# Token numbers from ScalarE's queue alone, and new stage orders on TensorE, ScalarE, VectorE and GpSimd

### Which function is being tuned?

```python
# x (16,128,256), ctx (16,128,512), two masks of 128 rows
# wide layer (0 and 3)
q, k, v = x @ Wq, ctx @ Wk, ctx @ Wv          # 16 heads of 64
logits = einsum(q, k) * 64 ** -0.5
logits[..., :, token_indices_A] += -20 * (1 - mask_A)[:, None]   # set in a zero bias, B after A
logits[..., :, token_indices_B] += -20 * (1 - mask_B)[:, None]
x = softmax(logits) @ v @ Wo + bo + x
# grouped layer (1 and 2)
xn = rmsnorm(x) * norm_w
q, k, v = xn @ wq, ctx @ wk, ctx @ wv         # 16 query heads, 4 key/value heads of 16
x = x + softmax(q @ k / 4) @ v @ wo
```

### What was edited?

SyncE no longer issues two of the four small transfers of token numbers; ScalarE issues all four, ahead of the transfer of the masks. All four stage tables are rewritten: some stages stand elsewhere in the same engine's list, and some `round`, `prep`, `shift`, `exphi` and `expo` stages are moved to another engine. The arithmetic stays. The heads of the tables and the transfers are shown; the rest of the tables is cut.

```diff
 ORDER = {
     "pe": """
-        masks.0 query.0.0 bias.0 query.0.2 query.0.3 query.0.1 keys1.0.0 keys2.0.0 keys3.0.0 keys.0.0 keys1.0.1 keys2.0.1 keys3.0.1
-        keys.0.1 keys1.0.2 keys2.0.2 keys1.0.3 keys3.0.2 score.0.0.0 keys.0.2 vals1.0.0.0 keys2.0.3 shift.0.0.0 keys3.0.3 keys.0.3
...
+        masks.0 bias.0 query.0.0 query.0.1 query.0.2 query.0.3 keys1.0.0 keys2.0.0 keys3.0.0 keys1.0.1 keys2.0.1 keys.0.0
+        keys3.0.1 keys.0.1 keys1.0.2 keys2.0.2 keys3.0.2 keys.0.2 score.0.0.0 keys1.0.3 keys2.0.3 keys3.0.3 keys.0.3 vals1.0.0.0
...
     "act": """
-        query.0.0 query.0.2 round.4 bias.0 query.0.3 query.0.1 round.6 round.7 keys.0.0 keys.0.1 round.10 round.9 keys.0.2 round.11
...
+        query.0.0 query.0.1 round.4 bias.0 query.0.2 round.5 round.6 query.0.3 keys.0.0 round.7 keys.0.1 round.9 round.10 keys.0.2
...
     "dve": """
-        extras.c extras.0 extras.q extras.3 round.3 query.0.0 query.0.2 prep.4 round.5 prep.5 query.0.3 query.0.1 prep.6 keys.0.0
-        prep.7 round.8 keys.0.1 prep.8 score.0.0.0 keys.0.2 prep.9 prep.11 keys.0.3 score.0.0.1 expo.0.0.0.0 prep.15 expo.0.0.0.1
...
+        extras.c extras.q extras.0 extras.3 query.0.0 round.3 prep.3 query.0.1 prep.4 query.0.2 prep.5 prep.6 query.0.3 round.8
+        keys.0.1 keys.0.0 prep.8 score.0.0.0 keys.0.2 prep.10 keys.0.3 prep.9 score.0.0.1 prep.11 prep.14 round.15 vals.0.0.0
...
     "pool": """
-        prep.3 ones.0 ones.1 ones.3 prep.10 prep.12 front.0.1 prep.16 prep.13 prep.18 prep.20 expo.0.0.1.0 prep.21 expo.0.1.0.0
...
+        prep.7 prep.13 expo.0.0.0.0 ones.0 front.0.0 front.0.1 expo.0.0.1.1 prep.17 expo.0.1.0.1 expo.0.1.0.0 prep.16 prep.19
...
@@ -469,11 +469,6 @@
                     sp.dma_start(dst[:, :, 0:2 * P], src[:, :, 0:2 * P]).then_inc(first_units_loaded, 16)
                     sp.dma_start(dst[:, :, 2 * P:], src[:, :, 2 * P:]).then_inc(slot_loaded[slot(j)], 16)
-
-                    sp.wait_ge(pool_ready, TOKENS_CLEARED)
-                    for e in range(2):
-                        rows = slice(HALF * e + 2, HALF * e + 4)
-                        sp.dma_start(tokens[rows, :], token_ids).then_inc(tokens_loaded, 16)
                 else:
@@ -773,9 +768,8 @@
             act.wait_ge(pool_ready, TOKENS_CLEARED)
-            for e in range(2):
-                rows = slice(HALF * e, HALF * e + 2)
-                act.dma_start(tokens[rows, :], token_ids).then_inc(tokens_loaded, 16)
+            for first in (0, 2, HALF, HALF + 2):
+                act.dma_start(tokens[first:first + 2, :], token_ids).then_inc(tokens_loaded, 16)
             act.dma_start(mask_rows[:, :], masks).then_inc(masks_loaded, 16)
```

More of the change, by code:

```diff
@@ L68 @@
     "pe": """
-        masks.0 query.0.0 bias.0 query.0.2 query.0.3 query.0.1 keys1.0.0 keys2.0.0 keys3.0.0 keys.0.0 keys1.0.1 keys2.0.1 keys3.0.1
-        keys.0.1 keys1.0.2 keys2.0.2 keys1.0.3 keys3.0.2 score.0.0.0 keys.0.2 vals1.0.0.0 keys2.0.3 shift.0.0.0 keys3.0.3 keys.0.3
-        vals2.0.0.0 expo.0.0.0 vals1.0.1.1 score.0.0.1 vals1.0.1.0 vals3.0.0.0 vals2.0.1.1 vals3.0.1.1 shift.0.0.1 vals.0.0.0
-        vals.0.1.1 expo.0.0.1 vals2.0.1.0 score.0.1.0 vals3.0.1.0 vals1.0.0.1 mix.0.0.0.0 vals2.0.0.1 vals3.0.0.1 shift.0.1.0
@@ L73 @@
[L73 to L84, removed]
@@ L85 @@
-        mix.3.1.0.0 turno.3.0.3 proj0.3.0 mix.3.1.0.1 proj1.3.0 mix.3.1.1.0 turno.3.1.0 proj2.3.0 mix.3.1.1.1 proj.3.0 proj0.3.1
-        turno.3.1.2 turno.3.1.3 proj1.3.1 proj2.3.1 proj.3.1
+        masks.0 bias.0 query.0.0 query.0.1 query.0.2 query.0.3 keys1.0.0 keys2.0.0 keys3.0.0 keys1.0.1 keys2.0.1 keys.0.0
+        keys3.0.1 keys.0.1 keys1.0.2 keys2.0.2 keys3.0.2 keys.0.2 score.0.0.0 keys1.0.3 keys2.0.3 keys3.0.3 keys.0.3 vals1.0.0.0
+        shift.0.0.0 vals2.0.0.0 expo.0.0.0 score.0.0.1 vals3.0.0.0 vals1.0.1.0 vals1.0.1.1 vals2.0.1.1 shift.0.0.1 vals2.0.1.0
@@ new lines @@
+        vals.0.0.0 expo.0.0.1 score.0.1.0 vals3.0.1.0 vals.0.1.0 vals1.0.0.1 mix.0.0.0.0 vals3.0.1.1 vals2.0.0.1 vals3.0.0.1
+        mix.0.0.0.1 shift.0.1.0 vals.0.1.1 score.0.1.1 expo.0.1.0 vals.0.0.1 small.1 mix.0.0.1.0 shift.0.1.1 turno.0.0.0 small.2
+        mix.0.0.1.1 expo.0.1.1 turno.0.0.1 mix.0.1.0.0 proj0.0.0 proj1.0.0 mix.0.1.0.1 proj2.0.0 proj.0.0 mix.0.1.1.0 turno.0.1.0
+        mix.0.1.1.1 turnx.1.0 turno.0.1.1 proj0.0.1 query.1.0 proj1.0.1 proj2.0.1 score.1.0.0 proj.0.1 keys1.3.0 keys2.3.0
@@ new lines @@
+        shift.1.0.0 expo.1.0.0 score.1.0.1 keys3.3.0 turnx.1.1 keys.3.0 shift.1.0.1 expo.1.0.1 query.1.1 keys1.3.2 keys2.3.2
+        score.1.1.0 keys3.3.2 vals1.3.1.0 mix.1.0.0 shift.1.1.0 expo.1.1.0 score.1.1.1 vals2.3.1.0 mix.1.0.1 vals3.3.1.0 keys.3.2
+        shift.1.1.1 vals.3.1.0 turno.1.0.0 expo.1.1.1 mix.1.1.0 proj.1.0 keys1.3.3 keys2.3.3 keys3.3.3 mix.1.1.1 keys.3.3
+        turno.1.1.0 turnx.2.0 proj.1.1 query.2.0 vals1.3.0.0 vals2.3.0.0 score.2.0.1 turnx.2.1 vals3.3.0.0 vals.3.0.0 shift.2.0.1
@@ new lines @@
+        expo.2.0.1 score.2.0.0 query.2.1 vals1.3.1.1 vals2.3.1.1 shift.2.0.0 expo.2.0.0 score.2.1.0 vals3.3.1.1 vals1.3.0.1
+        mix.2.0.1 shift.2.1.0 vals.3.1.1 score.2.1.1 expo.2.1.0 mix.2.0.0 vals2.3.0.1 vals3.3.0.1 shift.2.1.1 turno.2.0.0
+        vals.3.0.1 expo.2.1.1 proj.2.0 keys1.3.1 mix.2.1.0 turnx.3.0 keys2.3.1 keys3.3.1 mix.2.1.1 keys.3.1 query.3.0.0
+        turno.2.1.0 query.3.0.1 score.3.0.0 proj.2.1 shift.3.0.0 turnx.3.1 expo.3.0.0 score.3.0.1 query.3.1.0 shift.3.0.1
+        mix.3.0.0.0 expo.3.0.1 score.3.1.0 query.3.1.1 mix.3.0.0.1 shift.3.1.0 expo.3.1.0 mix.3.0.1.0 score.3.1.1 turno.3.0.0
@@ L87 @@
+        mix.3.0.1.1 shift.3.1.1 expo.3.1.1 mix.3.1.0.0 turno.3.0.2 turno.3.0.3 proj0.3.0 mix.3.1.0.1 proj1.3.0 mix.3.1.1.0
+        turno.3.1.0 proj2.3.0 mix.3.1.1.1 proj.3.0 proj0.3.1 turno.3.1.2 turno.3.1.3 proj1.3.1 proj2.3.1 proj.3.1
     """,
     "act": """
-        query.0.0 query.0.2 round.4 bias.0 query.0.3 query.0.1 round.6 round.7 keys.0.0 keys.0.1 round.10 round.9 keys.0.2 round.11
-        shift.0.0.0 round.12 keys.0.3 expo.0.0.0.0 exphi.0.0.0.0 expo.0.0.0.1 round.15 exphi.0.0.0.1 round.13 round.14 round.16
@@ L91 @@
[L91 to L102, removed]
@@ L103 @@
-        turno.3.1.0 turno.3.1.2 turno.3.1.3
+        query.0.0 query.0.1 round.4 bias.0 query.0.2 round.5 round.6 query.0.3 keys.0.0 round.7 keys.0.1 round.9 round.10 keys.0.2
+        keys.0.3 shift.0.0.0 round.13 round.11 expo.0.0.0.0 expo.0.0.0.1 round.14 exphi.0.0.0.0 shift.0.0.1 vals.0.0.0
+        expo.0.0.1.0 round.12 round.16 round.17 expo.0.0.1.1 exphi.0.0.1.0 vals.0.1.0 exphi.0.0.1.1 shift.0.1.0 round.19
+        vals.0.1.1 round.21 vals.0.0.1 expo.0.1.0.0 round.22 exphi.0.1.0.1 expo.0.1.0.1 small.1 turno.0.0.0 round.24 small.2
@@ new lines @@
+        exphi.0.1.1.0 turno.0.0.1 expo.0.1.1.0 round.20 expo.0.1.1.1 exphi.0.1.1.1 front.1.0 turno.0.1.0 round.28 turnx.1.0
+        turno.0.1.1 query.1.0 round.26 round.25 front.1.1 shift.1.0.0 expo.1.0.0.0 expo.1.0.0.1 exphi.1.0.0.0 turnx.1.1
+        shift.1.0.1 keys.3.0 query.1.1 expo.1.0.1.0 expo.1.0.1.1 exphi.1.0.1.0 round.18 shift.1.1.0 expo.1.1.0.0 exphi.1.1.0.0
+        exphi.1.1.0.1 expo.1.1.0.1 shift.1.1.1 keys.3.2 turno.1.0.0 vals.3.1.0 expo.1.1.1.0 expo.1.1.1.1 exphi.1.1.1.0
+        exphi.1.1.1.1 front.2.0 keys.3.3 turno.1.1.0 turnx.2.0 round.30 front.2.1 query.2.0 turnx.2.1 round.27 shift.2.0.1
@@ new lines @@
+        vals.3.0.0 expo.2.0.1.0 expo.2.0.1.1 exphi.2.0.1.1 exphi.2.0.1.0 query.2.1 exphi.2.0.0.0 expo.2.0.0.0 exphi.2.0.0.1
+        expo.2.0.0.1 shift.2.1.0 vals.3.1.1 expo.2.1.0.0 expo.2.1.0.1 exphi.2.1.0.1 exphi.2.1.0.0 turno.2.0.0 vals.3.0.1
+        expo.2.1.1.0 exphi.2.1.1.0 exphi.2.1.1.1 expo.2.1.1.1 turnx.3.0 keys.3.1 query.3.0.0 turno.2.1.0 query.3.0.1 turnx.3.1
+        expo.3.0.0.0 exphi.3.0.0.0 expo.3.0.0.1 query.3.1.0 shift.3.0.1 exphi.3.0.1.1 exphi.3.0.1.0 expo.3.0.1.0 expo.3.0.1.1
@@ L104 @@
+        query.3.1.1 shift.3.1.0 expo.3.1.0.0 expo.3.1.0.1 exphi.3.1.0.1 exphi.3.1.0.0 turno.3.0.0 expo.3.1.1.0 expo.3.1.1.1
+        exphi.3.1.1.1 turno.3.0.3 turno.3.0.2 turno.3.1.0 turno.3.1.2 turno.3.1.3
     """,
     "dve": """
-        extras.c extras.0 extras.q extras.3 round.3 query.0.0 query.0.2 prep.4 round.5 prep.5 query.0.3 query.0.1 prep.6 keys.0.0
-        prep.7 round.8 keys.0.1 prep.8 score.0.0.0 keys.0.2 prep.9 prep.11 keys.0.3 score.0.0.1 expo.0.0.0.0 prep.15 expo.0.0.0.1
-        vals.0.0.0 prep.14 score.0.1.0 prep.17 shift.0.1.0 expo.0.0.1.1 mix.0.0.0.0 vals.0.1.1 score.0.1.1 mix.0.0.0.1 vals.0.0.1
@@ L109 @@
[L109 to L116, removed]
@@ L117 @@
-        turno.3.0.0 expo.3.1.0.1 mix.3.1.0.0 turno.3.0.2 mix.3.1.0.1 expo.3.1.1.1 mix.3.1.1.0 turno.3.0.3 turno.3.1.0 mix.3.1.1.1
-        proj.3.0 turno.3.1.2 turno.3.1.3 proj.3.1
+        extras.c extras.q extras.0 extras.3 query.0.0 round.3 prep.3 query.0.1 prep.4 query.0.2 prep.5 prep.6 query.0.3 round.8
+        keys.0.1 keys.0.0 prep.8 score.0.0.0 keys.0.2 prep.10 keys.0.3 prep.9 score.0.0.1 prep.11 prep.14 round.15 vals.0.0.0
```

(21 more changed lines are left out.)

### What does the profiler show before the change?

One profiled execution on the slowest core, in us unless ns is written; L12 is line 12 of the kernel. 1 busy time (PEld: TensorE's weight loads), 2 busy tenths in 40 slices (PEclk: granted clock), 3 DMA queues, 4 the chain that ended last, 5 costly groups with the idle time before them and its releaser, 6 DMA issues.

```text
span 137.7 us, 4091 instructions; the slowest of 8 cores (134.2 to 137.7 us)
## 1 busy us (share of the span) xinstructions
PE 123.1 (89%) x1646; PEld 93.7 (68%) x1646; DVE 100.5 (73%) x211; ACT 84.7 (62%) x165; POOL 72.9 (53%) x71
## 2 busy tenths in 40 slices
PE   0295999999999999979999998799999989999992
PEld 0154788876455699957886686456668958878871
DVE  1359797978778959675747777579998576878851
ACT  3001338556999899884588893556677237767510
POOL 6100530075469797989596595187486009183300
PEclk9999999999999999999999999999999999999999
DMA  4999999989999998000000000000000000000011
GB/s 125 157 309 314 296 361 295 314 265 341 311 352 259 265 325 284 20 0 0 5 2 5 0 5 0 0 0 5 2 7 0 5 0 5 0 5 0 5 38 38
DMA packets 5622, 16.25 MB, mean 118 GB/s; under 512 B 738, under 2 KB 1508, under 8 KB 5604
## 3 DMA queue, kind: packets, MB, share of 16 engines
q1 hardware_dynamic: 5592, 16.00, 38.0%
q10 hardware_dynamic: 12, 0.00, 0.0%
HBM read 15.73 MB, written 0.26 MB: 116 GB/s over the span
## 4 chain that ended last, share of the span: by engine, by line
PE 81%; DVE 7%; DMA 4%; issue 3%; ACT 2%; POOL 2%; SPq 0%; DVEq 0%; POOLq 0%; ACTq 0%
PE ring L496 39%; PE ring L761 9%; PE expo_bank L695 9%; PE ring L502 6%; PE mix_bank L742 4%; DMA tokens<-token_ids 4%; PE ring L751 3%; PE expo_bank L704 2%; PE mix_bank L731 2%; DVE shift_in_True L1008 2%; PE max_banks L675 2%; PE max_banks L659 2%; PE max_banks L668 1%; PE max_banks L662 1%; PE ring L596 1%
## 5 line engine op out<-in xcount | busy, mean ns | idle before, releaser
L1143 POOL TENSOR_TENSOR expo_lo<-expo,expo_hi 128x512 f16<-128x512 f32 x22 | 25.3, 1159 | 13.7 <-ACT expo_hi L866 13.1
L858 ACT ACTIVATE expo<-expo_bank 128x512 f32<-128x512 f32 x32 | 18.8, 602 | 9.0 <-PE expo_bank L704 9.0
L866 ACT ACTIVATE expo_hi<-expo_bank 128x512 f16<-128x512 f32 x30 | 18.0, 611 | 0.0
L496 PE MATMUL ring<-ctx_t_hi,w_k_hi 128*128 128x256 f16 x64 | 17.5, 273 | 0.0
L496 PE MATMUL ring<-ctx_t_lo,w_k_hi 128*128 128x256 f16 x64 | 17.4, 273 | 0.0
L496 PE MATMUL ring<-ctx_t_hi,w_k_lo 128*128 128x256 f16 x64 | 17.4, 272 | 0.0
L1104 POOL TENSOR_TENSOR w_v_lo<-staging,w_v_hi 128x1024 bf16<-128x1024 f32 x5 | 11.3, 2262 | 9.5 <-ACT w_v_hi L773 9.5
L773 ACT ACTIVATE queries_hi<-ring 128x512 f16<-128x512 f32 x8 | 4.8, 601 | 16.1 <-PE ring L502 14.3
L502 PE MATMUL ring<-staging 128*128 128x256 f32 x32 | 11.9, 554 | 2.0 <-DMA staging<-weights 2.0
L1008 DVE TENSOR_REDUCE shift_in_True<-max_banks 128x8 f32<-128x1024 f32 x8 | 9.8, 1223 | 3.4 <-PE max_banks L662 3.2
L496 PE MATMUL ring<-w_v_hi,ctx_t_hi 128*128 128x512 f16 x32 | 12.2, 381 | 0.0
(11 more groups left out here) (165 smaller groups left out, 390.0 us busy)
## 6 DMA issues: line engine op xcount, KB each, us to landing
staging<-weights SPq DMA_DIRECT2D x25, 512.0 KB, 9.8
staging<-weights SPq DMA_DIRECT2D x5, 256.0 KB, 6.0
staging<-ctx_turned SPq DMA_DIRECT2D x1, 512.0 KB, 8.0
staging<-x_turned SPq DMA_DIRECT2D x1, 256.0 KB, 2.6
x_in<-x_rows SPq DMA_DIRECT2D x1, 256.0 KB, 9.1
bo<-out_bias SPq DMA_DIRECT2D x1, 256.0 KB, 8.8
out<-x_in SPq DMA_DIRECT2D x2, 128.0 KB, 1.7
tokens<-token_ids ACTq DMA_DIRECT2D x2, 0.1 KB
```

Source lines behind the costliest of these rows:

```text
L496: mm = nc.tensor.matmul(dst, lhs(a, c), rhs(b, c), start=c == 0 and a + b == 0, stop=c == chunks - 1 and a == 1)
L858: nc.scalar.activation(expo[:, n % P_LANES, :], expo_bank[n % 2][:, :], ACT.Exp).then_inc(exped, 1)
L866: nc.scalar.activation(expo16[0][:, n % P16_LANES, :], expo_bank[n % 2][:, :], ACT.Exp).then_inc(exp_hi["act"], 1)
L1143: nc.gpsimd.tensor_tensor(lo, expo[:, n % P_LANES, :], hi, ALU.subtract).then_inc(split_pool, 1)
```

### What were the times without the change?

| | before |
|---|---|
| median of 3 runs (lowest, highest) | 140.01 us (139.97, 141.68) |
| span of the profiled execution, slowest core | 137.7 us |
| spans of the eight cores | 134.2 to 137.7 us |
| TensorE busy | 123.1 us (89%) |
| VectorE busy | 100.5 us (73%) |
| ScalarE busy | 84.7 us (62%) |
| GpSimd busy | 72.9 us (53%) |
| granted TensorE clock, slowest core | 0.999 |
| chain that ended last, by engine | PE 81%, DVE 7%, DMA 4%, issue 3%, ACT 2%, POOL 2% |

### What did the forecast say?

The prediction took the head to be bound by the token numbers, awaited until 7.87 us. It summed 140.0 - 3.8 (head) + 1.0 (waits for busy helpers) = 137.2 us, and forecast 137.0 us, range 134.8 to 139.4 us.

### What happened to the run time?

Slower: a run takes 4.1% more time than it did.

The changed kernel took 147.47 us (median of 4 runs, 145.61 to 148.41), the kernel before 140.58 us beside it (4 runs). One of the four runs after (148.41 us) was in the chip's slower state; without it the ratio is 1.041, with a 95% interval of 1.034 to 1.048: slower. The profiled execution after took 145.61 us, with a span of 143.8 us on its slowest core.

What follows compares the result with a forecast made beforehand.

Steps and rivals of the forecast that it cites:

- The later orders I count as zero.: Stage orders after the head: reordering them was taken to change the time by zero.
- The chance of 0.03 for a slower kernel: Whole kernel: chance 0.03 of slower by over 2%, beside 0.54 for faster by over 2% and 0.43 for within 2%.
- ScalarE will now and then hold TensorE up: 33 to 58 us: an earlier TensorE waits now and then for nearly full ScalarE, VectorE and GpSimd; 1 us taken off.
- The rival that I priced at 139.5 us: 33 to 58 us: ScalarE sets the stretch, the head's gain becomes waits, time stays 139.5 us; no separate chance given.
- The head: 3.5 to 4 us at the first key: Head: earlier mask columns, bias and tokens bring the keys to about 16.5 us, a gain of 3.5 to 4 us.
- The gap ahead of the bias: Head: TensorE's 1.83 us idling before the bias goes, with 0.47 us for the bias, 2.3 us in all.
- The faster pace of the queries: Head: without the gap, query matmuls go sooner from 0.47 to 0.33 us each, an estimated 1.5 us more.
- the tokens, expected to be used from 5 us: Head: tokens land at about 5 us, so VectorE's marks end near 11.5 us instead of 14.53 us.
- the split of the context and the first weights: Head: keys must await it; after the marks, two VectorE rounds and rests of 1.22 us per operand, keys about 16.5 us.

### Why was the prediction wrong?

**The outcome and its cause.** 137.0 us was forecast and 147.5 us measured; the ratio to the kernel before is 1.041. The main cause is that the new tables put VectorE's preparations and rests beside GpSimd's, where both are stretched, and in front of what TensorE waits for. In 26 to 52 us of a core at full clock TensorE was busy for all of the 26 us before and for 23.2 after, while VectorE went from 21.6 to 25.4 us, and all of that rise is stretching: four instructions took 4.4 us more than their shortest, against 0.4 before. Two of them, 2.9 us longer together, stand directly ahead of the rest of the values, for which TensorE waits 2.6 us. At the start of layer 1 the norm took 2.21 us instead of 0.35, and TensorE waits 1.9 us for it. VectorE makes a score maximum for each of the 16 pairs of head groups; from the first of them to the end a core at full clock takes 112.7 us instead of 108.8, and such cores end at 139.4 us instead of 135.25. With two of the preparations (`prep.12`, `prep.14`) given to GpSimd, the first wait was gone and 1.1 us of the 3.9 came back. With the new tables in layer 0 alone, layer 0 lost the same 2.1 us. That it is the stretching and not the order alone is shown for layer 1, where the norm took 0.35 us again once GpSimd's rests and a preparation of VectorE were put behind it, and the wait went; for layer 0 it is an estimate from the durations.

**The clock.** The remaining 3 us or so come from it: behind these waits the granted clock is 0.5 for 3.4 or 6.8 us on some cores. 6.8 us of it lengthened the time from the 6th to the 7th maximum from 5.10 to 8.05 us, and the slowest core of a run is one of those.

**"The later orders I count as zero."** This step failed, and with it the sign. The tables show what moved. VectorE gets `prep.3`, `prep.10`, `prep.12`, `prep.21`, `prep.23`, three `round`, three `shift`, six `exphi` (the rounded exponentials) and eight `expo` stages (on VectorE their rests), and gives away two `prep`, one `round`, six `shift`, two `exphi` and six `expo`. Its busy time rose by 10.4 us, of which some 5 us are stretching beside GpSimd. What the later orders cost, at a full clock, was 3.9 us. The chance of 0.03 for a slower kernel rested on this zero.

**"ScalarE will now and then hold TensorE up", 1 us.** The right kind of doubt, set on the wrong engine. ScalarE fell from 24.2 to 19.3 us in those 26 us; no wait of TensorE for it appears. The rival that I priced at 139.5 us rested on ScalarE too.

**The head: 3.5 to 4 us at the first key.** Mis-sized; it measured 0.7 us over the median of the cores, and the head alone, put on the kernel before, changed nothing in the time (135.0 us at full clock for both). The gap ahead of the bias was real, 1.1 to 3.3 us on seven of the eight cores, and went with the new order. The faster pace of the queries, estimated at 1.5 us, could be 8 x (0.47 - 0.33) = 1.1 us by the lines that it was read from, and by the medians it was 1.0. But the masks were not priced: sent behind four transfers of tokens, they landed at 5.3 to 6.8 us, and with the bias in front the queries begin at 7.5 us (median of the cores) where they began at 5.8. So they end 1.8 us earlier only, at 16.6 us instead of 18.3. I had also summed on the slowest core of the trace, whose keys were the latest of all, at 20.3 us against a median of 18.2. And the tokens, expected to be used from 5 us, were first used at 7.2 us (median), since VectorE makes the mask columns ahead of them and these wait for the masks; the marks ended at 13.2 us, not 11.5. From there to the first key VectorE's steps took 4.3 us and not the 5.0 that I gave them (a round takes 0.68 us, not 1.22). So the split of the context and the first weights, which I had rightly named as the next limit, let the keys begin at 17.5 us and not at 16.5, and took another 1.1 us of the 1.8.

**The collision of VectorE and GpSimd.** It was not in the forecast's sum at all. A rest of 0.68 us took 2.6 us when GpSimd had begun one of its own, and the norm of 0.35 us took 2.2 us. With GpSimd's preparations put behind, the norm took 0.35 us again, but another rest, moved beside them, took 2.6 us, and the kernel was 1.4 us slower still from the first maximum to the end.

**What was not the cause.** All cores of the first traced execution of the changed kernel ran at a clock of 0.81 for some 7.5 to 15 us from the keys on. Run again, the changed kernel had no such stretch and took 146.2 us, so that isn't the loss. The four cores with the longest such stretch took 6.65 us from the first to the second maximum instead of 5.22, but three of them 6.79 us from the third to the fourth instead of 8.72: VectorE set the pace there, and a slower TensorE only waited less.

### What carries over to other kernels?

Where a change reorders helpers, look at what now stands ahead of each instruction that frees a buffer of the bounding engine, and what the other helper does beside it; here the same 21 us of VectorE's work became 25. Price a VectorE instruction that reads only from SBUF, and one of GpSimd, with the other's next to it, not by its mean, and keep it out of the chain if they meet. VectorE's instructions that take an input out of PSUM kept their durations here. And work a gain out from the median of the cores: the slowest core of one trace may be late for reasons of its own.

### What did the runs show of the hardware?

- VectorE's rests and norms from SBUF can take 2 us more beside an instruction of GpSimd (0.68 to 2.61 us, 0.35 to 2.21 us), and end 0.15 to 0.5 us after it; GpSimd's were stretched as well (`inv_rms` 0.56 to 1.22 us). Rests out of PSUM were not: `vals_lo`, 113 times beside GpSimd, took 0.70 us at most.
- The clock of 0.5 comes after a wait of 1.9 or 2.6 us on some cores and not on others of the same kernel with the same waits, behind 13 of 28 such waits: one core of a trace kept 1.000 and ended at 137.9 us, another had 0.963 and ended at 144.1 us. In the trace of the kernel before, three cores had a granted clock of 0.5 for 3.4 us after pauses of 1.9 to 3.3 us ahead of the bias, and one, at 84 us, behind two pauses of 0.7 and 0.8 us. The Trainium skill, "TensorE: Matmul & The Clock Gate", section "HAM oscillation — how this bites in real kernels", describes such a fall to half after waits for a DMA; these traces agree, with waits for VectorE.
- A third level, 0.81, stood for 7.5 to 15 us from the keys on on all eight cores of the first trace of the changed kernel, and not in the second. The Trainium skill, "TensorE: Matmul & The Clock Gate", section "Seeing it yourself", tells of a limit at 13/16 of the clock (0.8125) for a whole die when three of its cores run dense matmuls. The level agrees. The extent doesn't: with only the head changed, cores 0, 1, 4 and 5 of one execution had a mean clock of 0.83 and the other two cores of each die 1.0. What brings it on is not shown.
